# Expert routing by sorted rows in DRAM and indirect transfers, in place of select matrices

### Which function is being tuned?

```python
x = hidden_states.reshape(-1, h)                 # layer norm of the residual, 512 x 512
logits = x @ gate_w
top_id = jnp.argmax(logits, axis=-1)
xs = x * jax.nn.sigmoid(jnp.max(logits, axis=-1, keepdims=True))
act = silu(einsum('th,ehi->eti', xs, rt_gate)) * einsum('th,ehi->eti', xs, rt_up)
routed = einsum('eth,te->th', einsum('eti,eih->eth', act, rt_down), one_hot(top_id, E))
return swiglu(x, sh_gate, sh_up, sh_down) + routed
```

### Which lines change?

The scaled tokens are written row by row to a DRAM array of 8 x 128 rows at place 128 x expert + rank, by four indirect transfers that GpSimd issues. The array is filled with zeros early in the first stage (eight 256 KB stores). It is read back in two loads of four experts each. TensorE then only transposes an expert's 128 tokens (four 128x128 transposes), and ScalarE and VectorE split them in place of GpSimd. The outputs of experts 0 to 6 are kept by ScalarE, stored to a second DRAM array by GpSimd's queue, and, after the seventh store, gathered by four indirect transfers into a zeroed tile; VectorE adds them. Only the last expert keeps select matrices: four transposes and eight put-back matmuls. The core of the diff:

```diff
@@ feed_forward, gpsimd @@
-            for n in range(pieces.SLOTS, count):
-                if n == 2 * pieces.SLOTS - 1:
-                    split_tokens(0)
-                    split_tokens(1)
...
+            pool.wait_ge(s.ln2.hTl, NT)
+            for t in range(NT):
+                pool.wait_ge(place, 3)
+                pool.wait_ge(xs, t + 1)
+                pool.wait_ge(s.blanked, 16 * E)
+                pool.indirect_dma_start(d["sorted_rows"], bass.IndirectOffsetOnAxis(ap=m.place_i[:, t:t + 1], axis=0), m.h[:, t, :], None,
+                                        bounds_check=E * P - 1, oob_is_err=False).then_inc(scattered, 16)
+            pool.wait_ge(scattered, 16 * NT)
+            for k in range(2):
+                if k:
+                    pool.wait_ge(lg_ps, 1)
+                    pool.wait_ge(sh_sil, IC)
+                else:
+                    pool.wait_ge(lgT_ps, 1)
+                pool.dma_start(m.xr[k][:, :, :], d["sorted_rows"].rearrange("(k e p) n -> k p e n", k=2, p=P)[k]).then_inc(sorted_loaded[k], 16)
+            pool.wait_ge(sh_in, IC)
+            pool.memset(m.yg[:, :, :], 0.0).then_inc(y_blank, 1)
+            for e in range(LAST):
+                pool.wait_ge(y_kept, e + 1)
+                pool.dma_start(d["y_rows"][e * P:(e + 1) * P, :], m.yr[e % 2][:, :]).then_inc(y_stored[e % 2], 16)
+            pool.wait_ge(y_stored[0], 16 * 4)
+            pool.wait_ge(y_stored[1], 16 * 3)
+            pool.wait_ge(y_blank, 1)
+            for t in range(NT):
+                pool.indirect_dma_start(m.yg[:, t, :], None, d["y_rows"], bass.IndirectOffsetOnAxis(ap=m.place_i[:, t:t + 1], axis=0),
+                                        bounds_check=LAST * P - 1, oob_is_err=False).then_inc(y_back, 16)
@@ feed_forward, tensor @@
-            def gather(half):
...
+            def turn_tokens(e):
+                pe.wait_ge(sorted_loaded[e // 4], 16)
...
+                    last = pe.transpose(ps[:, turned_bank(e), c * P:(c + 1) * P], m.xr[e // 4][:, e % 4, c * P:(c + 1) * P], ident)
+                last.then_inc(xg_ps, 1)
...
                 if half == 0:
-                    gather(0)
+                    turn_tokens(0)
+                    turn_tokens(1)
...
             for e in range(E):
                 gate_up(e, 0)
                 if e:
                     turn_act(e - 1, 1)
                 else:
-                    turn_sel(0)
+                    turn_sel()
+                    pe.wait_ge(selT, 1)
                 gate_up(e, 1)
                 turn_act(e, 0)
                 if e == 0:
-                    gather(1)
-                    turn_sel(1)
-                if e == 5:
-                    for t in range(NT):
-                        if t == 3:
-                            pe.wait_ge(added, 1)
-                        put_back(0, t, put_bank(0, t), range(4))
-                    pe.wait_ge(added, 3)
+                    turn_tokens(2)
+                elif e + 2 < E:
+                    turn_tokens(e + 2)
                 if e:
                     down(e - 1)
             turn_act(E - 1, 1)
-            pe.wait_ge(added, NT)
-            for t in range(NT):
-                put_back(1, t, put_bank(1, t), range(3))
             down(E - 1)
+            pe.wait_ge(act_made, 2 * E)
             for t in range(NT):
-                put_back(1, t, put_bank(1, t), range(3, 4))
+                put_back(t)
@@ feed_forward, scalar @@
-            def hi_of_y(e):
...
+            def keep_y(e):
                 act.wait_ge(y_ps, e + 1)
+                if e >= 2:
+                    act.wait_ge(y_stored[e % 2], 16 * (e // 2))
+                act.activation(m.yr[e % 2][:, :], ps[:, 5, :], ACT.Copy).then_inc(y_kept, 1)
...
+            def hi_of_tokens(e):
+                act.wait_ge(xg_ps, e + 1)
+                if e >= 2:
+                    act.wait_ge(gu, 2 * (e - 1))
+                act.activation(m.xgh[e % 2][:, :, :], ps[:, turned_bank(e), :].rearrange("p (c n) -> p c n", c=DC), ACT.Copy).then_inc(xg_hi, 1)
@@ feed_forward, vector @@
+            def add_gathered():
+                dve.wait_ge(y_back, 16 * NT)
+                for t in range(NT):
+                    dve.tensor_tensor(m.x[:, t, :], m.x[:, t, :], m.yg[:, t, :], ALU.add).then_inc(y_added, 1)
...
             lo_of_act(2 * E - 1)
-            lo_of_y(E - 1)
-            add_back(1)
+            add_gathered()
+            lo_of_y()
+            for t in range(NT):
+                add_put(t)
```

More of the change, by code:

```diff
@@ L128, in __init__ @@
         self.early = small("early_results", [P, 8])
+        self.place = small("place", [P, NT])
+        self.beyond = small("beyond", [P, NT])
+        self.place_i = small("place_int", [P, NT], I32)
         self.over = small("overflow", [P, 1])
@@ L161, in __init__ @@
         self.tot = at("scaled_den", 180, [P, N])
+        self.blank = at("blank", 180, [P, N])
         self.oT = at("attendedT", 182, [P, DC, N])
@@ L206, in __init__ @@
         self.xsl = at("xs_lo", 32, [P, NT, D], F32R)
-        self.sel = at("select", 146, [P, NT, 4, P], F32R)
-        self.xg = [at("gatheredT0", 16, [P, DC, 4 * P]), at("gatheredT1", 190, [P, DC, 4 * P])]
-        self.selT = at("selectT", 170, [P, E, N], F32R)
+        self.sel = at("select", 146, [P, NT, P], F32R)
+        self.selT = at("selectT", 148, [P, N], F32R)
+        self.xr = [at("sorted_tokens0", 16, [P, 4, D]), at("sorted_tokens1", 190, [P, 4, D])]
         self.act = at("act", 186, [P, INNER])
@@ L212, in __init__ @@
         self.actTl = [at(f"actT_lo{s}", 158 + 8 * s, [P, INNER], F32R) for s in range(2)]
[L213 to L216, removed]
+        self.xgh = [at(f"sortedT_hi{s}", 198 + 4 * s, [P, DC, P], F32R) for s in range(2)]
+        self.xgl = [at(f"sortedT_lo{s}", 200 + 4 * s, [P, DC, P], F32R) for s in range(2)]
+        self.yr = [at(f"y_rows{s}", 24 + 2 * s, [P, D]) for s in range(2)]
+        self.yh = at("y_hi", 28, [P, D], F32R)
+        self.yl = at("y_lo", 30, [P, D], F32R)
+        self.yg = at("y_of_tokens", 32, [P, NT, D])
         self.wg = at("over_gate", 50, [P, DC, INNER])
@@ L357, in cross @@
     xb, fed, x1 = sem("x_biased"), sem("fed"), sem("x1_made")
+    blank, s.blanked = sem("blank_made"), sem("sorted_rows_blanked")
     wkv_loaded, wq_loaded, wkv_hi, wq_hi = (sem(x) for x in ("wkv_loaded", "wq_loaded", "wkv_hi_made", "wq_hi_made"))
@@ L420, in _ @@
             for q in range(SLOTS, PAIRS + 9):
+                if q == SLOTS:
+                    sp.wait_ge(blank, 1)
+                if SLOTS <= q < SLOTS + E:
+                    e = q - SLOTS
+                    sp.dma_start(d["sorted_rows"][e * P:(e + 1) * P, :], m.blank[:, :]).then_inc(s.blanked, 16)
                 if q < PAIRS:
@@ L699, in scale_den @@
                 pool.wait_ge(alpha_made, b)
+                if b == 1:
+                    pool.wait_ge(s.blanked, 16 * E)
                 pool.tensor_tensor(m.tot[:, :], before, m.alpha[:, :], ALU.mult).then_inc(tot_made, 1)
@@ L705, in scale_attended @@
                 pool.tensor_tensor(m.oT[:, c, :], m.oT[:, c, :], m.alpha[:, :], ALU.mult).then_inc(o_scaled, 1)
+            pool.memset(m.blank[:, :], 0.0).then_inc(blank, 1)
             for n in range(SPLIT_AHEAD):
@@ L1427, in feed_forward @@
                          "rank_made", "counts_made", "over_made", "over_int_made"))
-    xs, xs_hi, xs_lo = sem("xs_made"), sem("xs_hi_made"), sem("xs_lo_made")
+    xs, far, place, scattered, sorted_loaded = sem("xs_made"), sem("beyond_made"), sem("place_made"), sem("xs_scattered"), [
+        sem(f"sorted_loaded{k}") for k in range(2)]
     sh_in, sh_sil, sh_act, sh_hi, sh_lo, sh_out, x3 = (sem(x) for x in (
         "sh_projected", "sh_silu_made", "sh_act_made", "sh_act_hi_made", "sh_act_lo_made", "sh_down_done", "x3_made"))
-    sel, selT_ps, selT, xg_ps, xg = (sem(x) for x in ("sel_made", "sel_turned", "selT_made", "gathered", "xg_made"))
-    xg_hi, xg_lo = sem("xg_hi_made"), sem("xg_lo_made")
+    sel, selT_ps, selT, xg_ps = (sem(x) for x in ("sel_made", "sel_turned", "selT_made", "sorted_turned"))
+    xg_hi, xg_lo, y_kept, y_blank, y_back, y_added = (sem(x) for x in (
+        "xg_hi_made", "xg_lo_made", "y_rows_made", "y_of_tokens_blank", "y_of_tokens_gathered", "y_of_tokens_added"))
+    y_stored = [sem(f"y_rows_stored{k}") for k in range(2)]
     gu, sil, act_made, a_ps, actT_hi, actT_lo, y_ps, y_hi, y_lo, put, added = (sem(x) for x in (
@@ L1441, in feed_forward, with turned_bank, put_bank @@
     HALF = INNER // 2
-    def put_bank(half, t):
-        return ((6, 7, 5, 6), (6, 7, 0, 1))[half][t]
+    LAST = E - 1
+    def turned_bank(e):
+        return 2 + e if e < 2 else 6 + e % 2
+    def put_bank(t):
+        return (6, 7, 0, 1)[t]
     with nc.Block() as block:
@@ L1464, in _ @@
             for t in range(NT):
-                sp.wait_ge(added, NT + t + 1)
+                sp.wait_ge(added, t + 1)
```

(161 more changed lines are left out.)

### What does the profiler show before the change?

One profiled execution on the slowest core, in us unless ns is written; L12 is line 12 of the kernel. 1 busy time (PEld: TensorE's weight loads), 2 busy tenths in 40 slices (PEclk: granted clock), 3 DMA queues, 4 the chain that ended last, 5 costly groups with the idle time before them and its releaser, 6 DMA issues. The chain is left out here.

```text
span 841.8 us, 10836 instructions
## 1 busy us (share of the span) xinstructions
PE 792.6 (94%) x3894; PEld 660.9 (79%) x3894; DVE 529.4 (63%) x760; ACT 429.4 (51%) x716; POOL 348.3 (41%) x257
## 2 busy tenths in 40 slices
PE   4999999999999999999878499999999799999997
PEld 3887888888888888778666499988788678888785
DVE  5324444544454447978669887734474368999792
ACT  5446555555555546665265466622124236878470
POOL 1566444574447535993066898080000111122000
PEclk9999999999999999999999599999999989999999
DMA  8322332333323214612200500110024428999661
GB/s 329 104 86 72 98 101 100 101 100 100 100 76 100 66 39 172 234 33 85 87 14 4 196 2 1 50 52 1 6 94 150 150 100 312 371 361 354 232 268 51
DMA packets 22789, 104.29 MB, mean 124 GB/s; under 512 B 3024, under 2 KB 4304, under 8 KB 15312
## 3 DMA queue, kind: packets, MB, share of 16 engines
q1 hardware_dynamic: 22736, 103.59, 34.8%
HBM read 102.53 MB, written 1.05 MB: 123 GB/s over the span
## 5 line engine op out<-in xcount | busy, mean ns | idle before, releaser
L751 DVE TENSOR_TENSOR partial_max<-partial_max,banks 128x512 f32<-128x512 f32 x60 | 41.2, 687 | 147.1 <-PE banks L457 147.1
L682 POOL TENSOR_TENSOR ctxT_lo<-ctxT,ctxT_hi 128x512 fp32r<-128x512 f32 x64 | 82.7, 1293 | 89.8 <-ACT ctxT_hi L564 89.7
L993 DVE TENSOR_TENSOR piece_lo<-piece,piece_hi 128x2048 fp32r<-128x2048 f32 x48 | 111.5, 2358 | 9.8 <-ACT piece_hi L983 9.8
L682 POOL TENSOR_TENSOR ctx_lo<-ctx,ctx_hi 128x512 fp32r<-128x512 f32 x64 | 84.5, 1320 | 74.6 <-ACT ctx_hi L568 74.4
L455 PE MATMUL banks<-g_hi,ctxT_hi 128*128 128x512 f32 x256 | 100.9, 394 | 3.5 <-DVE g_lo L834 2.5
L500 PE MATMUL banks<-probsT_hi,ctx_hi 128*128 128x512 f32 x256 | 100.8, 394 | 0.6 <-issue 0.4
L456 PE MATMUL banks<-g_hi,ctxT_lo 128*128 128x512 f32 x256 | 100.4, 392 | 0.0
L457 PE MATMUL banks<-g_lo,ctxT_hi 128*128 128x512 f32 x256 | 100.3, 392 | 0.0
L502 PE MATMUL banks<-probsT_lo,ctx_hi 128*128 128x512 f32 x256 | 99.7, 390 | 0.0
L501 PE MATMUL banks<-probsT_hi,ctx_lo 128*128 128x512 f32 x256 | 99.6, 389 | 0.0
L1478 POOL TENSOR_TENSOR gatheredT_hi<-gatheredT,consts 128x512 fp32r<-128x512 f32 x8 | 14.5, 1812 | 186.9 <-PE banks L314 100.1
(11 more groups left out here) (252 smaller groups left out, 1888.2 us busy)
## 6 DMA issues: line engine op xcount, KB each, us to landing
piece<-in_pieces SPq DMA_DIRECT2D x54, 1024.0 KB, 4.9
ctxT<-in_ctxT SPq DMA_DIRECT2D x32, 512.0 KB, 3.6
ctx<-in_ctx SPq DMA_DIRECT2D x32, 512.0 KB, 3.3
w_qv<-in_W_qv SPq DMA_DIRECT2D x4, 1024.0 KB, 6.4
w_q<-in_Wq SPq DMA_DIRECT2D x1, 2048.0 KB, 7.7
w_o<-in_Wo SPq DMA_DIRECT2D x1, 2048.0 KB, 8.2
x_res<-in_x SPq DMA_DIRECT2D x2, 512.0 KB, 4.4
out<-x_res SPq DMA_DIRECT2D x4, 256.0 KB, 2.2
```

Of the source, the lines that this page charges most:

```text
L682: return pool.tensor_tensor(out, raw, hi.bitcast(F32), ALU.subtract)
L751: dve.tensor_tensor(part, part, ps[:, score_bank(n), :], ALU.max).then_inc(maxed, 1)
L993: eng.tensor_tensor(lo[:, :, :], raw[:, :, :], hi[:, :, :].bitcast(F32), ALU.subtract).then_inc(self.lo_made[n % self.SLOTS], 1)
```

### How fast was the old version?

| what | value |
|---|---|
| median of 3 runs | 845.03 us (844.02 to 845.07) |
| profiled execution, and its span | 843.67 us, 841.8 us |
| PE busy | 792.6 us (94%), 3894 matmuls |
| DVE, ACT, POOL busy | 529.4, 429.4, 348.3 us |
| DMA | 104.29 MB, mean 124 GB/s |
| feed-forward stage | from about 590 us to the end |

### What was predicted before the run?

The prediction took the tensor engine to set the end of the routed stage, with expert 6's trip ending last. Its terms, 27 - 2 - 6.5, gave about 18.5 us gained: 826.5 us, range 816 to 836.

### Did it help?

The kernel now needs 2.5% less time.

| what | before | after |
|---|---|---|
| median | 845.05 us (844.02 to 845.81, 4 runs) | 823.86 us (823.43 to 824.37, 4 runs) |
| profiled execution, and its span | 843.67 us, 841.8 us | 824.37 us, 822.6 us |
| PE busy, matmuls | 792.6 us, 3894 | 767.6 us, 3778 |
| DVE, ACT, POOL busy | 529.4, 429.4, 348.3 us | 516.0, 427.8, 339.5 us |
| DMA | 104.29 MB | 112.34 MB |

The ratio is 0.975 (95% interval 0.9736 to 0.9764): 21.2 us less by the medians. The two profiled executions differ by 19.3 us, and their spans by 19.2 us; the profiled execution of before, 843.67 us, was quicker than all four timed runs of that kernel, that of after the slowest of its four.

A forecast was written before the change was run, and what follows sets the result against it.

The forecast's parts named there:

- TensorE loses about 27 us, all of it on the chain: Routed stage: 128 matmuls (about 29 us) and select transposes (3 us) leave; eight put-backs (1.8) and token transposes (3.5) come.
- The stall at expert 0 stays: At expert 0 VectorE still waits for the piece landing 6.08 us after 662.20, and TensorE for the turned select matrix.
- 2 us of stalls because the stores bring the transfers to their limit: Steady stage: storing 0.26 MB beside each expert's 6.3 MB needs about 373 GB/s against 367 seen; 2 us charged.
- The trip of expert 6's rows ends last and puts the low part 6 to 7 us late: At the end: gathered rows come about 12 us after expert 6's product, four adds take 2.7 us before the low part.
- the TensorE term: Routed stage: the 27 us that TensorE was to lose from its queue, the gain in the sum.
- the stall term: Steady stage: the 2 us charged for stalls from stores beside the weights, taken off the gain; not expert 0's stall.
- the tail: End of the kernel: the low part some 6 to 7 us behind TensorE, taken off the gain as 6.5 us.
- The strongest way to the other side: At the end, slow row-by-row gathers behind the seventh store hold it for 30 us, giving 852 us; slower had chance 0.06.

### Why was the prediction right?

The main cause of the 21.2 us is the removal of 120 wide matmuls (128 taken out, 8 kept) from TensorE's queue, which sets the end through nearly all of the routed stage: TensorE waited there 6.6 of 229.4 us before and 7.1 of 202.2 after. With 96 idle matmuls of the same size put back at the removed ones' places the kernel took 846.4 us beside 845.7 for the kernel before on the same chip, so that of the gain 21.9 us were gone, where 96 x 0.227 us is 21.8. Within the noise (the 95% interval of its ratio is 0.9999 to 1.0019, some 0.8 us to either side) this leaves no room for a gain from freed vector work or a freer weight stream that the matmuls had been hiding.

Every profile can be cut in two at ScalarE's copy of expert 7's product, which waits for the last large product of TensorE:

| kernel | rank matmuls begin, copy begins, span ends (us) | routed stage | from the copy to the end |
|---|---|---|---|
| before | 604.79, 834.22, 841.8 | 229.4 us | 7.6 us |
| changed | 606.25, 808.40, 822.6 | 202.2 us | 14.2 us |
| changed, 96 idle matmuls put back | 606.72, 830.67, 845.0 | 224.0 us | 14.3 us |
| changed, expert 6's store and gather left out | 606.71, 809.11, 816.6 | 202.4 us | 7.5 us |
| changed, low part ahead of the adds | 606.62, 808.99, 820.6 | 202.4 us | 11.6 us |
| changed, outputs put back by select matrices | 606.09, 825.42, 832.7 | 219.3 us | 7.3 us |

Point by point:

- **TensorE loses about 27 us, all of it on the chain.** Right. The routed stage is 27.3 us shorter, of which TensorE's busy time makes 27.7 (222.8 us before, 195.1 after; 120 x 0.227 is 27.2) and its waits take back 0.4. A new wait of 1.5 us for expert 7's last activations, which the put-back matmuls used to cover, stands against waits of 0.2, 0.3 and 0.7 us around the select steps that are gone.
- **The stall at expert 0 stays, since VectorE waits there for a piece that lands late.** Right in size, 5.6 us after and 5.4 before, but not in its reason. In the changed kernel no landing stands in this chain: when TensorE ends expert 0's first products at 662.7, ScalarE makes the activation, then the high part of a piece, VectorE the low part, its share of the activation and only then the copy of the turned select matrix, which TensorE waits for; these steps end at 668.7. In the kernel before the same steps follow one another, as its ScalarE shows (start us, us, engine, line, operation, idle before):

```profile
667.65 0.60 ACT L1728 ACTIVATE act<-banks 128x512 f32<-128x512 f32 x1 [13.92 <-PE banks L314]
668.37 1.91 ACT L983 ACTIVATE piece_hi<-piece 128x2048 fp32r<-128x2048 f32 x1
```

  The high part began 0.72 us after the activation, in the changed kernel 0.50 us (662.75 and 663.25). The landing at 668.28, which the chain names, thus cost some 0.2 us; the order of the two queues makes the rest. That the size came out is luck in this respect. Another order was not tried.
- **2 us of stalls because the stores bring the transfers to their limit.** This is the step that failed, in size: the period of an expert was 17.69 us where 72 matmuls and 12 transposes at their pace are 17.6, with no wait of TensorE in that stage. The weight pieces did land later, a median of 6.7 us after their issue between 680 and 800 us against 4.9 between 700 and 780 us before, and the stores took 5.9 us; ScalarE's waits for pieces rose from 1.6 to 21.3 us. But the transfers as a whole went on to 381 GB/s in one stretch and 369 on average, and the ring of six pieces hid the rest. That 367 GB/s was the limit had been read from a stage whose demand was about that (six pieces of 1.05 MB in 17.28 us are 364 GB/s).
- **The trip of expert 6's rows ends last and puts the low part 6 to 7 us late.** Right, and nearly in size. The rows landed at 812.43 us, 11.7 us after expert 6's product, whose copy began at 800.75 (12 had been estimated), and the low part started at 814.85 where the copy of expert 7's product had ended at 809.0, 5.9 us late. That 12 came so near is in part luck: a gather had been priced at a plain store's 2.2 us and took 3.6, and five issues at 1 to 1.5 us and two trips of 2.2 add to 9.4 to 11.9, of which the top was used. With that trip left out the kernel took 818.8 us beside 845.7 for the kernel before there, 5.8 us less than the change; from the copy to the end its trace has 6.7 us less. With the low part merely put ahead of the four adds it took 822.1 us, 2.4 less than the change and 2.6 by the traces, so that much is the order in VectorE's queue and the rest the landing.
- **Missed in that step:** TensorE had nothing to do for 7.3 us there. The window of the put-back shows what came of it, first in the changed kernel and then in the one without the trip, where the idle time was 1.5 us (stretch, length, busy us of PE, PEld, DVE, ACT and POOL with instructions in brackets, granted clock, DMA share, GB/s):

```profile
815.60:819.50 3.90, 3.75 (x8) 2.48 (x8) 2.10 (x4) 0.00 (x0) 0.00 (x0) 0.50 0.24 86
```

```profile
810.50:813.00 2.50, 2.08 (x8) 1.43 (x8) 1.68 (x3) 0.00 (x0) 0.00 (x0) 1.00 0.05 18
```

  At a granted clock of 0.50, the 1.2 GHz level, eight matmuls take 3.75 us, at 1.00 they take 2.08. The adds follow them one by one, so from the start of the low part to the end it was 7.8 us (822.6 - 814.85) instead of 6.9 without the trip (816.6 - 809.74) and 7.0 in the kernel before (841.8 - 834.85): some 0.8 to 0.9 us. The Trainium skill, TensorE: Matmul & The Clock Gate, Part 1: The HAM clock gate, describes a matmul clock that is halved when the engine has been idle; these two rows agree.

The sum of the prediction, 27 - 2 - 6.5 = 18.5 us, gave 826.5 us; 823.86 were measured. By the profiled executions the same terms are 27.3 - 0 - 6.6 = 20.7 us, the 6.6 being 5.8 for the later low part and 0.8 for the slower clock: the TensorE term is 0.3 us under, the stall term 2 us too pessimistic, the tail 0.1 us off. The spans differ by only 19.2 us because the routed stage begins 1.5 us later in the changed kernel's profile. The medians' 21.2 is 0.5 us over the 20.7.

The strongest way to the other side, gathers going row by row and holding the end for 30 us, did not come: GpSimd issued each of the four in 1.0 us, 1.3 us apart, and the last landed 3.6 us after. The Trainium skill, DMA: Bandwidth & Descriptors, section Anatomy of one DMA, gives a GpSimd transfer 2.0 us and its bytes at 436 GB/s, which for 256 KB is 2.6 us as an estimate; the quiet plain store at the end landed in 2.29 us, a little under, and the indirect gathers in 3.3 to 3.6 us, above it.

The two halves of the change, tried apart: with the tokens sorted through DRAM but the outputs put back by select matrices the kernel took 835.7 us beside 845.7 before. The input half is worth about 10.0 us (7.6 to 10.6 by the interval) and the output half about the other 11.2, though only the latter carries the trip at the end; by the table it is 10.4 and 10.3.

Open: the 1.5 us by which the routed stage begins later. It begins at 606.1 to 606.7 us in all five profiles of kernels with the early fill, but of the kernel before there is one profile, of an execution quicker than its timed runs. At the first matmul the changed kernel was 0.31 us later (8.38 us instead of 8.07), and four further kernels with the same early part had 8.26 to 8.36. The rest has no fixed place: TensorE came to its full pace at 21.7 us in this profile and at 20.0 in the one before, but at 19.1 to 20.4 in the four others, three of which still began the routed stage later than this one. Between 440 and 505 us the granted clock was 0.87 on average in the kernel before and in the changed one, and 0.84 in the four others. How long TensorE ran at the lower clock thus differed between profiles with the same early part. The early fill with zeros was not taken away alone.

### What carries over to other kernels?

Where the chain of waits is one engine's queue without gaps, an instruction taken out of it is worth its pace there, in full, until another end comes last; price the new end too. Where the chain names a landing, look at whether the engine behind it would have been free any earlier: at expert 0 it would have gained some 0.2 us of a 5.4 us stall. Data that leaves the chip's inner memory and comes back costs two landings and the issues of the indirect transfers in sequence, here 11.7 us after the last producer: give it to all but the last pieces of work, and in the waiting engine's queue put what doesn't need it first. A transfer rate read from a stage that another engine paces may be that stage's demand and not a limit.

### What did the runs show of the hardware?

- Indirect transfers of 128 rows of 2 KB, in the quiet end: 1.0 us of GpSimd each to issue, 1.3 us from one to the next, and 3.3 to 3.6 us from issue to landing. With expert 6's trip left out the four began at 793 us, beside the last weights: 1.4 to 3.1 us each to issue and 4.2 to 5.3 to landing; the cause of the longer issue is open. The four that wrote the sorted rows took 1.0 to 1.2 us to issue and a median of 6.8 us to land. The gathers of the changed kernel (issue in ns and landing in us, least, median, most), then those without expert 6's trip:

```profile
L1518 POOL DMA_INDIRECT y_of_tokens<-y_rows,place_int x4: 998/1014/1089, 804.7 to 808.8; - x4
DMA to landing us min/median/max: 3.3/3.5/3.6
```

```profile
L1518 POOL DMA_INDIRECT y_of_tokens<-y_rows,place_int x4: 1432/2448/3093, 793.0 to 800.2; - x4
DMA to landing us min/median/max: 4.2/5.0/5.3
```

- 367 GB/s at a busy share of 0.99 was not the most that the transfers did: with stores beside the weights they did 381 GB/s at 1.00 over 20 us and 369 at 0.98 over six experts. The weights alone came no faster than before (6.29 MB in 17.69 us are 356 GB/s, before 364 in 17.28 us); whether they could is not shown.
- A 256 KB store took 2.29 us in quiet and 5.9 us (median) beside the weight stream, and cost TensorE no wait there.
